# A block of FFN, attention and FFN on one core: exponential without bias, operands of attention tile-major, parts stored once, keys of the last tiles first

### What is the reference?

```python
# x: (2, 1024, 128) f32; 16 heads of 8; FFN width 352; all f32
x = x + 0.5 * ffn(layernorm(x))
x = x + attn(layernorm(x))        # q, k rotated (RoPE); softmax(q k^T / sqrt(8)) v; W_o
x = x + 0.5 * ffn(layernorm(x))
def ffn(x): return fp4_linear(silu(fp4_linear(x, w_gate)) * fp4_linear(x, w_up), w_down)
def fp4_linear(x, w):             # both operands rounded to E2M1, with a scale per block of 16
    return einsum('bsk,nk->bsn', fp4_quant_dequant(x), fp4_quant_dequant(w))
```

### Which lines change?

- The exponential has no bias (before: -28); the factor 2^-40 is put into the values and the column of ones instead.
- `Kop` and `Qop` are laid out by tile, then head group; the rows of W_q, W_k, W_v and W_o are reordered so that one DRAM row of a tile holds 4 x 128 contiguous elements.
- High and low part are stored once each, keys and queries by separate DMAs; the repetition (queries high, high, low, low; keys high, low, high, low) is made by loads that read a row twice. Keys take 4 loads a tile, queries 8.
- In batch 0, keys of tiles 4 to 7 are stored and loaded ahead of the queries of those tiles, and a store is waited for only before the load that reads it.
- In the second half, the output projection of a tile goes 8 to 10 phases into the sequence instead of 0 to 5, one tile earlier; `d_high` and `d_low` of tile 5 stand a little earlier.

```diff
@@ -30,16 +30,16 @@
 NS = 2
 ROWS = 4 * DH
 RING = 4
-PART = G * 16
-STORES = 5 * 16
+STORES = 16 * 2
+KEYS, QUERIES = 16 * G, 16 * 2 * G
 VG = G * DH
 EPS = 1e-5
 SM_SCALE = 1.0 / float(np.sqrt(DH))
-BOUND = 28.0
-NORM_LIMIT = (BOUND / SM_SCALE) ** 2
+BOUND_BITS = 40
+NORM_LIMIT = (BOUND_BITS * float(np.log(2.0)) / SM_SCALE) ** 2
 PRED = float(np.float32(1.0 - 2.0 ** -24))
@@ -88,7 +88,7 @@
             return ctx.enter_context(nc.semaphore(name))
-        parts_dram = nc.dram_tensor("parts_dram", [B, 2 * ROWS * H, L], F32, kind="Internal").ap()
+        parts_dram = nc.dram_tensor("parts_dram", [B, 2 * G * 2 * DH, NT * NG * P], F32, kind="Internal").ap()
         shift_dram = nc.dram_tensor("shift_dram", [2, B * H, L], F32, kind="Internal").ap()
@@ -134,8 +133,8 @@
         norms = sb("norms", [P, B * NT, 2 * H])
         V = sb("V", [P, B * NT * D])
-        Kop = sb("Kop", [P, B, NG, L], F32R)
-        Qop = sb("Qop", [P, B, NG, L], F32R)
+        Kop = sb("Kop", [P, B, NT, NG, P], F32R)
+        Qop = sb("Qop", [P, B, NT, NG, P], F32R)
         Vop = [sb(f"Vop{i}", [P, NT, G, 32]) for i in range(2)]
@@ -433,29 +432,38 @@
             r = f % RING
             a.wait_ge(qkT_psum, f + 1)
             if f >= RING:
-                a.wait_ge(parts_stored[r], STORES * (f // RING))
+                for qk in range(2):
+                    stored(a, f - RING, qk)
             a.copy(qkT[:, r, :, :].rearrange("p k n -> p (k n)"), bank[:, 0:2 * P]).then_inc(qkT_ready, 1)
-        def d_store(sp, b, t):
-
-
-
-            i, cols = b * NT + t, slice(t * P, (t + 1) * P)
-            r = i % RING
-            dst = parts_dram[b, :, cols].rearrange("(q s p) n -> p q s n", q=2, s=4)
-            sp.wait_ge(low_ready, i + 1)
-            sp.dma_start(dst[:, 0, 0:2], partsT[:, r, 0]).then_inc(parts_stored[r], 16)
-            sp.dma_start(dst[:, 1, 0:2], partsT[:, r, 1]).then_inc(parts_stored[r], 16)
-            sp.dma_start(dst[:, 0, 2:4], partsT[:, r, 0]).then_inc(parts_stored[r], 16)
-            for k in range(2):
-                sp.dma_start(dst[:, 1, 3 - k], partsT[:, r, 1, k]).then_inc(parts_stored[r], 16)
-            sp.wait_ge(parts_stored[r], STORES * (i // RING + 1))
-
-        def load(sp, operand, qk, b, cols, sem):
-
-            view = parts_dram[b, qk * ROWS * H:(qk + 1) * ROWS * H, cols].rearrange("(r k m) n -> m r k n", k=NG, m=G)
+        def d_store(sp, b, t, qk):
+
+
+
+            i, r = b * NT + t, (b * NT + t) % RING
+            view = parts_dram[b].rearrange("(q a e) (t k n) -> q a t e k n", q=2, a=2, t=NT, k=NG)
+            for part, ready in enumerate([high_ready, low_ready]):
+                sp.wait_ge(ready, i + 1)
+                sp.dma_start(view[qk, part, t], partsT[:, r, qk, part]).then_inc(parts_stored[qk][r], 16)
+
+        def stored(e, i, qk):
+            e.wait_ge(parts_stored[qk][i % RING], STORES * (i // RING + 1))
+
+        def load(sp, operand, qk, b, first, last, sem):
+
+
+
+            rows = parts_dram[b, :, first * NG * P:last * NG * P].rearrange("(q a d m) c -> q m a d c", q=2, a=2, m=G)
             for m in range(G):
-                sp.dma_start(operand[32 * m:32 * m + ROWS, b, :, cols].bitcast(F32), view[m]).then_inc(sem, 16)
+                dst = operand[32 * m:32 * m + ROWS, b, first:last].rearrange("r t k n -> r (t k n)").bitcast(F32)
+                if qk:
+                    src = rows[qk, m].rearrange("a d c -> (a d) c")
+                    sp.dma_start(dst, src.unsqueeze(0).to_broadcast([2] + list(src.shape))).then_inc(sem, 16)
+                else:
+                    for a in range(2):
+                        src = rows[qk, m, a]
+                        sp.dma_start(dst[2 * DH * a:2 * DH * (a + 1)],
+                                     src.unsqueeze(0).to_broadcast([2] + list(src.shape))).then_inc(sem, 16)
@@ -514,7 +522,7 @@
         def late_outputs(p):
-            i = p - (MIXED - 1)
+            i = p - (MIXED - 2)
             return [i] if 3 <= i < 3 * QT else []
@@ -534,39 +542,59 @@
             sp.dma_start(wd_sb[:, :], wd).then_inc(w_loaded, 16)
             load_x(1)
             def one_tile(b, t):
-                cols = slice(t * P, (t + 1) * P)
-                d_store(sp, b, t)
-                load(sp, Kop, 1, b, cols, first_loaded[b] if t < QT else keys_loaded[b][t - QT])
-                if t < QT or b:
-                    load(sp, Qop, 0, b, cols, first_loaded[b] if t < QT else second_loaded[b])
+                d_store(sp, b, t, 1)
+                d_store(sp, b, t, 0)
+                stored(sp, b * NT + t, 1)
+                load(sp, Kop, 1, b, t, t + 1, first_loaded[b] if t < QT else keys_loaded[b][t - QT])
+                stored(sp, b * NT + t, 0)
+                load(sp, Qop, 0, b, t, t + 1, first_loaded[b] if t < QT else second_loaded[b])
...
-            for t in range(NT):
+            def keys(t):
+                stored(sp, t, 1)
+                load(sp, Kop, 1, 0, t, t + 1, keys_loaded[0][t - QT])
+
+            for t in range(QT):
                 one_tile(0, t)
-            load(sp, Qop, 0, 0, slice(QC, L), second_loaded[0])
+            d_store(sp, 0, QT, 1)
+            keys(QT)
+            d_store(sp, 0, QT + 1, 1)
+            d_store(sp, 0, QT + 2, 1)
+            keys(QT + 1)
+            d_store(sp, 0, QT + 3, 1)
+            keys(QT + 2)
+            keys(QT + 3)
+            for t in range(QT, NT):
+                d_store(sp, 0, t, 0)
+            for t in range(QT, NT):
+                stored(sp, t, 0)
+            load(sp, Qop, 0, 0, QT, NT, second_loaded[0])
...
@@ -585,11 +613,10 @@
         def _(g):
             g.memset(minus_half[:, :], -0.5).then_inc(consts_set, 1)
             g.memset(eps[:, :], EPS).then_inc(consts_set, 1)
-            g.memset(one[:, :], 1.0).then_inc(consts_set, 1)
-            g.memset(minus_bound[:, :], -BOUND).then_inc(consts_set, 1)
+            g.memset(bound[:, :], 2.0 ** -BOUND_BITS).then_inc(consts_set, 1)
             g.memset(bounded[:, :], -1).then_inc(consts_set, 1)
             for par in range(2):
-                g.memset(Vop[par][:, :, :, :], 1.0).then_inc(consts_set, 1)
+                g.memset(Vop[par][:, :, :, :], 2.0 ** -BOUND_BITS).then_inc(consts_set, 1)
             g.memset(v_stage[:, :, :], 1.0).then_inc(consts_set, 1)
             g.memset(A[:, :], 0.0).then_inc(consts_set, 1)
@@ -615,8 +642,9 @@
             over_tiles(g, tile_step, 1, NT - 2)
             tile_step(NT - 2, 0)
             tile_step(NT - 1, 1, last=True)
+            d_low(g, NT - 3)
             d_squares(g, NT - 1, 1)
-            for t in range(NT - 3, NT):
+            for t in range(NT - 2, NT):
                 d_low(g, t)
@@ -625,13 +653,14 @@
                 g.wait_ge(pv_done, (u - 1) * NT + SLOTS)
                 b, k = u // UNITS, u % NG
-                src = V[:, b * NT * D:(b + 1) * NT * D].rearrange("p (t h d) -> p t h d", t=NT, h=H)[:, :, k * G:(k + 1) * G]
-                ones = one[:, 0:1].unsqueeze(2).unsqueeze(3).to_broadcast([P, NT, G, DH])
-                g.tensor_tensor(Vop[u % 2][:, :, :, 0:DH], src, ones, ALU.mult).then_inc(vop_ready, 1)
+                src = V[:, b * NT * D:(b + 1) * NT * D].rearrange("p (t m k d) -> p t m k d", t=NT, m=G, k=NG)[:, :, :, k]
+                scale = bound[:, 0:1].unsqueeze(2).unsqueeze(3).to_broadcast([P, NT, G, DH])
+                g.tensor_tensor(Vop[u % 2][:, :, :, 0:DH], src, scale, ALU.mult).then_inc(vop_ready, 1)
             g.wait_ge(v_copied, NT)
-            g.tensor_copy(Vop[0][:, :, :, 0:DH], V[:, 0:NT * D].rearrange("p (t h d) -> p t h d", t=NT, h=H)[:, :, 0:G]
-                          ).then_inc(vop_ready, 1)
+            first = V[:, 0:NT * D].rearrange("p (t m k d) -> p t m k d", t=NT, m=G, k=NG)[:, :, :, 0]
+            g.tensor_tensor(Vop[0][:, :, :, 0:DH], first,
+                            bound[:, 0:1].unsqueeze(2).unsqueeze(3).to_broadcast([P, NT, G, DH]), ALU.mult).then_inc(vop_ready, 1)
             for e in range(2 * STEPS):
                 u, n = e // (2 * NT), e % (2 * NT)
                 if u < UNITS:
@@ -653,7 +682,7 @@
                     group_v(u + 1)
                 if u == UNITS and n == 1:
                     rstd_1(F2 + 2, 0)
-                for p in at_phase(e, 6):
+                for p in at_phase(e, 14):
                     for i in late_outputs(p):
                         rstd_1(F2 + i, i % 2)
@@ -754,8 +783,8 @@
             def last_of_head():
+                d_high(v, NT - 3)
                 d_rope(v, 0, NT - 1, NT - 1, 1, ps[3][:, 1, :])
-                d_high(v, NT - 3)
                 d_norms(v, NT - 1, NT - 1, 1)
@@ -781,10 +810,9 @@
                                 ALU.mult).then_inc(o_chain, 1)
                 v.wait_ge(o_chain, 2 * u + 2)
                 at = (b * NT + half * QT) * D
-                dst = A[:, at:at + QT * D].rearrange("p (t c) -> p t c", t=QT)[:, :, k * VG:(k + 1) * VG]
```

(90 more changed lines are left out.)

### What does the profiler show before the change?

The page is one execution under the profiler, slowest core; times in us unless marked ns, Lnnn a source line. Parts: engine busy times, 40 slices in busy tenths (PEclk is TensorE's granted clock), DMA queues, the critical chain, the costliest instruction groups (busy, mean ns, idle before and its releaser), DMA issues.

```text
span 464.0 us, 6630 instructions
## 1 busy us (share of the span) xinstructions
PE 382.6 (82%) x2191; PEld 156.5 (34%) x2191; DVE 298.5 (64%) x1031; ACT 302.1 (65%) x372; POOL 69.9 (15%) x157
## 2 busy tenths in 40 slices
PE   0368568559699999999999999999999999996753
PEld 0234234323132433323333333333333333332432
DVE  5899999873537466464755655665556655566795
ACT  1121122146579889898898989898998989983120
POOL 5012322331020211202211110010100101000100
PEclk9985875757879999999999999999999999998587
DMA  5000033343620311213121120000000010000000
GB/s 171 0 1 0 2 114 113 108 137 92 161 74 23 92 40 54 61 31 90 35 58 53 42 73 21 1 0 2 1 1 1 0 47 6 1 6 8 6 6 17
DMA packets 37424, 20.28 MB, mean 44 GB/s; under 512 B 3403, under 2 KB 36491, under 8 KB 37387
## 3 DMA queue, kind: packets, MB, share of 16 engines
q1 hardware_dynamic: 36811, 19.43, 14.3%
q10 hardware_dynamic: 576, 0.39, 0.3%
HBM read 10.37 MB, written 9.44 MB: 43 GB/s over the span
## 4 chain that ended last, share of the span: by engine, by line
PE 54%; ACT 15%; DVE 13%; SPq 8%; issue 4%; DMA 4%; POOL 1%; DVEq 0%; ACTq 0%; POOLq 0%
PE ps L1113 19%; ACT prob L935 14%; PE ps L1095 13%; SPq L458 5%; PE ps L344 4%; PE ps L301 4%; PE ps L298 4%; DMA parts_dram<-partsT 3%; PE ps L333 2%; PE ps L379 2%; PE ps L1121 2%; DVE bscale L231 1%; PE ps L471 1%; SPq L447 1%; DMA X<-x 1%
## 5 line engine op out<-in xcount | busy, mean ns | idle before, releaser
L935 ACT ACTIVATE prob<-ps,minus_bound 128x1024 f32<-128x1024 f32 x256 | 269.1, 1115 | 43.6 <-PE ps L1095 42.0
L1113 PE MATMUL ps<-prob,Vop 128*32 128x512 f32 x1024 | 139.9, 619 | 0.8 <-issue 0.8
L1095 PE MATMUL ps<-Qop,Kop 32*128 32x512 f32 x512 | 101.0, 509 | 17.9 <-ACT prob L935 12.0
L1095 PEld LDWEIGHTS ps<-Qop,Kop 32*128 32x128 f32 x512 | 41.9, 186 | 146.4 <-ACT prob L935 118.6
L350 DVE SCALAR_TENSOR_TENSOR X<-ps,X 128x128 f32<-128x128 f32 x32 | 9.3, 290 | 51.7 <-PE ps L344 51.5
L344 PE MATMUL ps<-wdT,hT 128*128 128x128 f32 (+1 forms) x192 | 33.9, 320 | 6.4 <-ACT hT L215 6.4
L284 POOL TENSOR_TENSOR rstd<-moments,eps 128x1 f32<-128x1 f32 x48 | 9.2, 191 | 190.9 <-DVE moments L479 126.6
L298 PE MATMUL ps<-wguT,xT 128*128 128x352 f32 x64 | 32.2, 590 | 3.9 <-ACT xT L215 3.8
L215 ACT COPY xT<-ps 128x128 f32<-128x128 f32 x21 | 5.6, 267 | 45.0 <-PE ps L371 27.2
L1113 PEld LDWEIGHTS ps<-prob,Vop 128*32 128x32 f32 x1024 | 20.4, 109 | 40.5 <-issue 36.0
L344 PEld LDWEIGHTS ps<-wdT,hT 128*128 128x128 f32 (+1 forms) x192 | 28.1, 220 | 13.0 <-ACT hT L215 10.4
(11 more groups left out here) (93 smaller groups left out, 460.5 us busy)
## 6 DMA issues: line engine op xcount, KB each, us to landing
parts_dram<-partsT SPq DMA_DIRECT2D x48, 128.0 KB, 1.9
Kop<-parts_dram SPq DMA_DIRECT2D x64, 64.0 KB, 2.2
Qop<-parts_dram SPq DMA_DIRECT2D x48, 64.0 KB, 2.3
parts_dram<-partsT SPq DMA_DIRECT2D x32, 64.0 KB, 1.7
X<-x SPq DMA_DIRECT2D x2, 512.0 KB, 6.0
Qop<-parts_dram SPq DMA_DIRECT2D x4, 256.0 KB, 5.0
out<-X SPq DMA_DIRECT2D x1, 512.0 KB, 2.9
out<-X SPq DMA_DIRECT2D x8, 64.0 KB, 1.6
```

What stands on the lines that cost most here:

```text
L935: a.activation(prob[:, step % SLOTS, 2 * pr:2 * pr + 2, :], ps[pr][:, :, :], ACT.Exp, bias=minus_bound[:, 0:1], scale=SM_SCALE).then_inc(p ...
L1095: last = pe.matmul(ps[pr][:, q, :], Kop[r0:r0 + ROWS, b, k, st * P:(st + 1) * P], Qop[r0:r0 + ROWS, b, k, half * QC:(half + 1) * QC], star ...
L1113: last = pe.matmul(ps[2][32 * j:32 * j + 32, u % 2, :], Vop[u % 2][:, st, j, :], prob[:, step % SLOTS, j, :], start=(st == 0), stop=(st == ...
```

### What were the times without the change?

| | before |
|---|---|
| median of the timed runs | 465.37 us |
| time of the profiled execution | 465.86 us, its span 464.0 us |
| busy: TensorE, VectorE, ScalarE, GpSimd | 382.6, 298.5, 302.1, 69.9 us |
| exponentials, 256 of 128x1024 | 269.1 us, 1115 ns each |
| values' matmuls / scores' matmuls | 139.9 us / 101.0 us |
| loads of the parts, 64 KB each | 64 of keys, 48 of queries, and 4 of 256 KB |

### What was predicted before the run?

Bounds: SP's queue from 67 us, TensorE's stall and half clock at the last key tile, then TensorE and ScalarE alternating. Sum: 465.4 - 4.2 - 3 - 2.5 + 2 = 457.7 us; predicted 457.5 us, range 452.5 to 463.

### Did it help?

Change in run time: +2.3%.

The changed kernel takes 476.31 us (median, 474.96 to 477.1) against 465.57 us (464.23 to 466.3): the ratio is 1.0231, 95% interval 1.0195 to 1.0267. It is 10.7 us slower; the forecast was 457.5 us.

What follows compares the result with a forecast made beforehand.

Steps and rivals of the forecast that it cites:

- a rest of the wait of 0.7 us: First four tiles, SP's queue: wait left after four stores; with these and 12 loads, about 10 us a tile.
- one exposed landing of 1.7 us: SP's queue after tile 3: one store's landing waited for, beside 8 stores and 16 loads; about 15 us instead of 26.
- strongest way to a slower kernel: 12 loads a tile cost over 0.6 us each, first scores 7 us or more later; near 469 us; slower 0.06.
- changes nothing that ends the time: Exponentials on ScalarE: the missing bias, like the wider packets, was to change nothing that ends the time; no term in the sum.
- The keys of the last tiles first: Queries of tiles 4 to 7 behind the keys: last keys land near 116 us, ahead of their use near 120.
- 4.2 for the stall: TensorE's standstill for the last key tile, 4.15 us before the change, is removed: 4.2 us gained.
- 3 for the slow clock behind it: TensorE's half-clock steps after the stall for the last key tile, removed: some 3 us gained over full-clock steps.
- The price: First four tiles dearer with 8 query loads, about 10 us a tile; first scores about 2 us later.
- The output's move: Second half: transpose and projection leave TensorE-bound steps for exponential-bound ones; ScalarE's copy takes back about half; 2 to 3 us gained.

### Why was the prediction wrong?

The forecast was 457.5 us (452.5 to 463), faster with 0.88; measured were 476.31 us. Point by point:

- **The main cause: each load ran on 2 of 16 DMA engines.** The change lets a load read every row twice and puts the two copies in the slowest dimension of its pattern. While query loads were issued, the DMA engines' share was 0.13 at 51 GB/s, two engines' worth. A tile's 512 KB of loads needs 10 us at that rate (an estimate), against 8 us in which they were issued, and the next store landed in 4.6 to 5.7 us instead of 1.75 us. The first scores moved from 98.46 to 116.21 us, and behind them TensorE stood still three times for keys, 8.0 us together. With the rows instead of the copies outermost, and everything else kept, the kernel took 452.14 us: this one thing costs 24.2 us, 12.7 us of it ahead of the first scores and 10.0 us in the first 32 exponentials by the profiled executions. The other way round, the same form put into the query loads of the kernel before took it from 465.1 to 480.95 us.
  The Trainium skill, DMA: Bandwidth & Descriptors, section "Why a DMA increments its semaphore by 16 and not by 1", says that a transfer issued from SP uses the largest number of engines up to 16 that divides the slowest dimension of both patterns, and its section "Rules for kernel authors" warns of a leading broadcast by name. By that rule, the trace agrees: 2 copies, a share of 0.13.
- **The step that failed** was the pricing of the stores and loads by their issue: 12 loads at 0.6 us and "a rest of the wait of 0.7 us" for a store made 10 us for each of the first tiles, and 8 stores, 16 loads and "one exposed landing of 1.7 us" made 15 us from there to the last keys. Measured were 13.75 us a tile, with 3.2 us of standing still for a store, and 33.4 us to the last keys (110.87 to 144.26 us), with three landings of 4.6 to 5.2 us on the chain and one of 8.7 us for the last load. The landing of 1.7 us was a measurement of the old pattern, and it was carried over to a new one. The prediction looked at how long SP took to hand out the loads and not at how long they took to run. Its strongest way to a slower kernel named the loads' issue time as the danger; the issue stayed at 0.61 us.
- **That the missing bias "changes nothing that ends the time" was wrong the other way.** The exponential fell from 1115 to 1025 ns, and removing the bias alone took the kernel from 465.1 to 454.73 us. The prediction itself had the chain alternate between TensorE and ScalarE; the exponential bounded enough steps for 256 x 90 ns = 23 us of busy time to give 10.4 us. The Trainium skill, ScalarE: Activation LUTs, section "What ACT_TABLE_LOAD costs", gives about 93 ns for a bias read from a tile; the 90 ns here agree.
- **The keys of the last tiles first: mechanism right, its cost off.** With the rows outermost in the loads, the stall of 4.15 us ahead of step 7 (the scores that need the last key tile) is gone, and the granted clock is 1.00 from 116 to 160 us, where in the kernel before it was 0.50 from 124 to 132 us. Compared with the kernel that only lacks the bias, which has the stall (4.61 us), the first 32 exponentials took 40.0 us instead of 47.2 us. These 7.2 us equal the forecast's 4.2 for the stall and 3 for the slow clock behind it, but partly by luck: 4.6 us are the stall, only 0.5 us lies behind it, and 2.0 us lie ahead of it. The price was mis-sized: the first tiles cost 11.07 us each, not 10, and the first scores came 5.0 us later, not 2. The 12 loads of a tile took 8.40 us, 0.70 us each with the gaps between them, not 7.2 us; the four stores with the rest of their landing took 2.67 us, as forecast. What is left is 2.6 us between the two times (454.73 and 452.14 us), where the forecast had 4.2 + 3 - 2 = 5.2 us.
- **The output's move gave nothing**: with the move alone the kernel took 465.51 us against 465.1 us (ratio 1.0017, 0.9998 to 1.0037), where 2.5 us were forecast. Its TensorE work went behind exponentials that bounded a step, and lies on the chain there too: TensorE has to do it before the next scores that ScalarE is waiting for. Between 270 and 400 us ScalarE waited 12.5 us for scores before and 13.0 us with the move. The 128 exponentials beside which the move acts took 155.6 us with it and 154.4 us without; with the short exponential it is the same, 150.0 us in the kernel with all of the change and the rows outermost, 149.6 us in the kernel that only lacks the bias. So the move did not gain in either kernel. That the work stays on the chain is measured; how the steps divide between the two engines, which would give the size, was not taken further.

Against the 13 further runs of the kernel before the loss is 11.2 us (465.1 to 476.31). Going from run to run it splits into -10.4 us for the bias (465.1 to 454.73), -2.6 us for all else with the loads well spread (454.73 to 452.14), and +24.2 us for the two engines (452.14 to 476.31).

### What carries over to other kernels?

When a transfer's pattern changes, its old landing time no longer prices it: look at its slowest dimension, and where that is a count of copies, put the rows outside and the copies inside. A DMA share that stands flat at 2/16 between issues shows it at a glance, and the damage may appear as the slow landing of another transfer, here the store behind the loads. Work moved to a step that another engine bounds need not be free there: here it went behind the exponentials and stayed on the chain. And a constant that can be folded into another operand is worth taking out of an instruction that bounds a loop, even at 90 ns each.

### What did the runs show of the hardware?

- Loads of 64 and 32 KB with the two copies outermost, in packets of 2 KB, kept two DMA engines' worth of time busy (a share of 0.13 of 16) at 51 GB/s together, about 26 GB/s each; with 16 or 8 rows outermost a store behind the loads landed in 2.0 us instead of 5.1 us.
- With query loads in that form but in packets of 512 B, SP took 1.5 to 2.3 us to issue the last load of a tile and 1.4 to 1.8 us for the store behind it, against 0.60 and 0.59 us in the kernel before.
- An exponential of 128x1024 from PSUM took 1115 ns with its bias in a 128x1 tile and 1025 ns without one.
- The page of the profile lists a median landing for the loads before (2.2 and 2.3 us) and none for those with the copies outermost, in the changed kernel and for the query loads of the kernel before in that form; in the kernel with the rows outermost the keys' loads have one again (2.4 us), and the queries' loads, with 8 rows outermost, have none.
- Behind the stalls of 3.40 and 2.70 us, which ended at 138.96 and 144.30 us in the changed kernel, TensorE's granted clock was 0.50 from 140 to 148 us, the lower of its two levels (1.2 GHz), and eight matmuls with the values took 1.94 us; in the kernel with the rows outermost, without those stalls, it was 1.00 in the same stretch and eight took 1.07 us.
